# Second local layer: rotary halves exchanged by DMA instead of by a second projection

### What is the reference?

```python
qkv = h @ wqkv
q, k, v = jnp.split(qkv, 3, axis=-1)
q, k, v = (to_heads(q), to_heads(k), to_heads(v))
q = l2norm(q) * qs
k = l2norm(k) * ksc
def rotate_half(x):
    x1, x2 = jnp.split(x, 2, axis=-1)
    return jnp.concatenate([-x2, x1], axis=-1)
q = q * cos * scale + rotate_half(q) * sin * scale
k = k * cos / scale + rotate_half(k) * sin / scale
```

### Which lines change?

In the second local layer only (`l > 0`), TensorE no longer makes the second projection. ScalarE copies each chunk out of PSUM before it squares it. SP then issues four DMAs per chunk, of 32 partitions x 512 f32 (64 KB) each, SBUF to SBUF, which exchange the halves of the two heads. VectorE multiplies the exchanged copy by the sin table, one step later than it did before: chunk `j - 2` in step `j`, where it was `j - 1`. The cos product stays at `j - 1`. The host no longer packs `qkr1` (512 KB).

```diff
+        self.half_turned = [s.sb(f"loc_half_turned{i}", [P, T]) for i in range(2)]
...
+        self.by_dma = l > 0
...
+    def sync(self, sp):
+        u, h = self.u, D_L // 2
+        for j in range(self.NQ if self.by_dma else 0):
+            sp.wait_ge(self.raw_ready, j + 1)
+            if j >= 2:
+                sp.wait_ge(self.m_used, j - 1)
+            for lo in range(0, P, D_L):
+                for a, b in ((lo, lo + h), (lo + h, lo)):
+                    sp.dma_start(u.half_turned[j % 2][a:a + h, :], u.raw[j % 2][b:b + h, :]).then_inc(self.halves[j % 2], 16)
...
-            if j < self.NQ:
+            if j < self.NQ and not self.by_dma:
                 if j:
                     pe.wait_ge(self.m_used, j)
                 pe.matmul(bank[2], w(f"qkr{l}")[:, j * P:(j + 1) * P], u.hs[:, :],
...
+                if self.by_dma:
+                    if j >= 2:
+                        act.wait_ge(self.halves[j % 2], 64 * (j // 2))
+                    act.activation(u.raw[j % 2], bank[j % 2], ACT.Copy).then_inc(self.raw_ready, 1)
                 act.activation(u.sq[j % 2], bank[j % 2], ACT.Square).then_inc(self.sq_ready, 1)
...
-            n = j - 1
+            n = j - (2 if self.by_dma else 1)
             if 0 <= n < self.NQ:
                 name = "q" if n < CL else "k"
-                dve.wait_ge(self.m_ready, n + 1)
+                if self.by_dma:
+                    turned = u.half_turned[n % 2][:, :]
+                    dve.wait_ge(self.halves[n % 2], 64 * (n // 2 + 1))
+                else:
+                    turned = bank[2]
+                    dve.wait_ge(self.m_ready, n + 1)
```

More of the change, by code:

```diff
@@ L141, in packed_early @@
     for l in range(DEPTH):
-        rest |= {f"qkv{l}": 3 * INNER, f"qkr{l}": 2 * INNER} if l else {}
+        rest |= {f"qkv{l}": 3 * INNER} if l else {}
         rest |= {f"wo{l}": CL * P, f"w1{l}": 2 * HID, f"w2{l}": len(HID_CUTS) * P}
@@ L707, in __init__ @@
         self.k, self.l, self.u, self.before = k, l, u, before
+        self.by_dma = l > 0
+        self.raw_ready, self.halves = s.sem(f"loc{l}_raw_ready"), [s.sem(f"loc{l}_halves{i}") for i in range(2)]
         self.nm, self.tot = (s.sb(f"loc{l}_{n}", [P, self.NG, self.GH]) for n in ("nm", "tot"))
@@ L965, in vector @@
                                   ALU.max).then_inc(self.summed, 1)
-            n = j - 1
+            n = j - (2 if self.by_dma else 1)
             if 0 <= n < self.NQ:
                 name = "q" if n < CL else "k"
-                dve.wait_ge(self.m_ready, n + 1)
+                if self.by_dma:
[4 more added lines that the diff above has]
+                    dve.wait_ge(self.m_ready, n + 1)
                 if n >= 2:
                     dve.wait_ge(self.scaled_qk, n - 1)
-                dve.scalar_tensor_tensor(u.t2[n % 2], bank[2], w(f"{name}sp{l}"), w(f"sin_{name}"),
+                dve.scalar_tensor_tensor(u.t2[n % 2], turned, w(f"{name}sp{l}"), w(f"sin_{name}"),
                                          ALU.mult, ALU.mult).then_inc(self.m_used, 1)
+            n = j - 1
             if 0 <= n < self.NQ:
@@ L1054, in _ @@
                 k.load(sp)
+                for layer in layers:
+                    layer.sync(sp)
             @block.tensor
```

### What does the profiler show before the change?

One profiled execution on the slowest core, in us unless ns is written; L12 is line 12 of the kernel. 1 busy time (PEld: TensorE's weight loads), 2 busy tenths in 40 slices (PEclk: granted clock), 3 DMA queues, 4 the chain that ended last, 5 costly groups with the idle time before them and its releaser, 6 DMA issues. The chain is left out here.

```text
span 724.2 us, 7898 instructions; the slowest of 8 cores (718.4 to 724.2 us)
## 1 busy us (share of the span) xinstructions
PE 606.4 (84%) x2209; PEld 301.7 (42%) x2209; DVE 556.2 (77%) x1250; ACT 334.1 (46%) x616; POOL 258.8 (36%) x234
## 2 busy tenths in 40 slices
PE   4877979889997989978999998994878477977986
PEld 2434445535555554544444444332463133332332
DVE  3898799877879998455868552877735889999996
ACT  1437768452356785413231222652315767734540
POOL 0470432114742331100000000330011198998995
PEclk9997799776876777677999997997757769987887
DMA  8930000000000000050121000000040213352320
GB/s 242 351 128 0 1 2 1 0 1 1 0 2 1 1 1 1 1 160 3 44 88 54 33 1 0 1 0 1 0 117 0 62 44 85 95 127 57 61 58 14
DMA packets 8459, 33.31 MB, mean 46 GB/s; under 512 B 960, under 2 KB 1216, under 8 KB 7776
## 3 DMA queue, kind: packets, MB, share of 16 engines
q1 hardware_dynamic: 8416, 32.81, 16.4%
HBM read 32.48 MB, written 0.33 MB: 45 GB/s over the span
## 5 line engine op out<-in xcount | busy, mean ns | idle before, releaser
L2174 DVE TENSOR_TENSOR_SCAN s_ss_st<-s_ss_da,s_banks 128x512 f32<-128x512 f32 x64 | 74.6, 1207 | 1.1
L879 POOL TENSOR_TENSOR s_loc_work<-s_loc_work,s_loc_tot 128x384 f32<-128x384 f32 x32 | 27.9, 872 | 66.9 <-DVE s_loc_tot L1013 66.9
L448 POOL TENSOR_SCALAR s_exps<-s_exps,s_inv 128x512 bf16<-128x512 bf16 x32 | 22.7, 711 | 79.0 <-DVE s_inv L635 79.0
L552 ACT ACTIVATE s_exps<-s_scores 128x512 bf16<-128x512 bf16 x64 | 39.8, 627 | 15.2 <-DVE s_scores L440 15.1
L618 DVE TENSOR_SCALAR_CACHE_REDUCE s_scores<-s_att_s 128x512 bf16<-128x512 f32 x64 | 43.5, 680 | 0.7 <-PE s_att_s L510 0.3
L624 DVE TENSOR_SCALAR_CACHE_REDUCE s_junk<-s_exps 128x512 bf16<-128x512 bf16 x64 | 43.6, 681 | 0.0
L2210 POOL TENSOR_TENSOR s_ss_hc<-s_ss_st,s_ss_cs 128x512 f32<-128x512 f32 x32 | 40.9, 1278 | 7.1 <-DVE s_ss_st L2174 7.0
L2311 PE MATMUL s_banks<-s_hid,s_experts 128*128 128x512 f32 x64 | 35.2, 678 | 8.7 <-DVE s_norm_cen L2373 8.7
L1412 DVE TENSOR_TENSOR s_hid<-s_gate,s_u_ps 128x512 f32<-128x512 f32 x32 | 22.0, 686 | 25.2 <-PE s_u_ps L1331 21.8
L2024 PE MATMUL s_banks<-s_ss_hc,held_pack 128*128 128x512 f32 x64 | 37.6, 672 | 2.7 <-DVE s_ss_hc L2184 1.7
L2215 POOL TENSOR_TENSOR s_ss_hc<-s_ss_st,s_ss_cs 128x512 f32<-128x512 f32 x31 | 39.6, 1278 | 0.0
(11 more groups left out here) (461 smaller groups left out, 1494.5 us busy)
## 6 DMA issues: line engine op xcount, KB each, us to landing
s_ss_cs<-held_c SPq DMA_DIRECT2D x32, 256.0 KB, 4.2
s_experts<-in_moe SPq DMA_DIRECT2D x8, 768.0 KB, 5.1
held_pack<-in_pack SPq DMA_DIRECT2D x1, 4947.5 KB, 40.8
s_experts<-in_moe SPq DMA_DIRECT2D x8, 512.0 KB, 6.6
held_pack_early<-in_pack_early SPq DMA_DIRECT2D x1, 3050.0 KB, 26.4
held_pack_early<-in_pack_early SPq DMA_DIRECT2D x1, 1357.0 KB, 9.7
held_packb<-in_packb SPq DMA_DIRECT2D x1, 1320.2 KB, 14.2
held_pack_early<-in_pack_early SPq DMA_DIRECT2D x1, 1024.0 KB, 17.0
```

Source lines behind the costliest of these rows:

```text
L552: act.activation(self.ex[:, u % self.EXPS, :], self.sc[:, u % self.SCORES, :], ACT.Exp).then_inc(self.e_ready, 1)
L2174: dve.tensor_tensor_scan(self.st[:, r, c, way], self.da[:, u % self.DEEP, c, way], self.dbu[:, c, way], 0.0, ALU.mult, ALU.add).then_inc(s ...
```

### How long did it take before?

| what | value |
|---|---|
| time, 3 runs | 724.51 us median (724.51 to 746.54) |
| profiled execution, its own time | 725.96 us |
| its span on the slowest core (core 6) | 724.2 us |
| spans of the 8 cores | 718.4 to 724.2 us |
| busy over the span | PE 84%, DVE 77%, ACT 46%, POOL 36% |
| L747 starts, second layer (us) | 170.56, 174.69, 179.35, 183.49, 188.15, 192.29, 196.95 |
| 188 to 192 us, busy of 4.00 us | PE 4.00, DVE 2.88, ACT 2.03, POOL 2.87; granted clock 0.81 |
| 192 to 196 us, busy of 4.00 us | PE 4.00, DVE 3.02, ACT 1.12, POOL 3.43; granted clock 0.81 |
| GpSimd sum of the two products, L867, one | 1.26 us |
| VectorE product L972, one | 0.75 us |

### Did it help?

Run time went up by 1.0%.

The changed kernel took 732.86 us in its profiled execution and 733.79 us in another undisturbed one, where the kernel before took 724.5 to 725.1 us in undisturbed ones. The ratio is 1.0101, with a 95% interval from 1.006 to 1.0142. On a second chip, beside runs of the kernel before, it was 1.0119 (1.0072 to 1.0167). So the change costs about 1%. Two of the four runs of the changed kernel on the first chip and one of the four of the kernel before had one die at a lower clock and are left out of the ratio.

What follows compares the result with a forecast made beforehand. TensorE was taken as the limit, its second projection costing about 9.2 us. From 724.5 us, 1 us won in the steps and 2 us lost at the stage's end gave about 725.5 us, between 720.5 and 730.5 us.

Steps and rivals of the forecast that it cites:

- The fast case: Second local layer: GpSimd's delay hides in buffer slack, four serial steps each win most of 1.15 us; about 721.5 us.
- the steps of the stage: Second local layer's q and k chunks: 0.25 us won per pair of steps, 1 us in all.
- The end of the stage: Last sum comes a step later; V projection and L448 behind it wait for GpSimd, about 2 us lost.
- The short steps: Four 4.14 us steps: TensorE already waits 0.93 us for ScalarE, so nothing won; added copy costs about 0.5 us each.
- The long steps: Other four steps: TensorE serial, 1.15 us could go, but GpSimd's L448 lets L486 start only 0.25 us earlier per pair.
- The four DMAs, just hidden: Between ScalarE's copy and the sin product: 64 KB transfers have about 4.8 us; a 256 KB one landed in 4.2 us.
- The worst case named: DMAs landing near 6 us hold the sin product and GpSimd 1.2 us in four steps, giving 730 us.

### Why was the prediction wrong?

I predicted 725.5 us, between 720.5 and 730.5, practically no change. It came out at 732.9 and 733.8 us. (The fast case that I named adds up to 721.9 us, not to 721.5.)

Two steps failed. I put the steps of the stage at 1 us won, from GpSimd's new times laid on the old schedule of the other engines; they lost 2.9 us (34.0 against 31.2 us from the first to the last cos product), by waits for GpSimd at full clock and by a clock of 0.50. And I had no term for the clock at all. The end of the stage, which I put at 2 us lost, lost 2.8 us.

The main cause of the measured slowdown is the order of work in GpSimd's queue. The sin product now comes a step later, so GpSimd's sum of the two products starts only behind the norm's clamp. The sum (1.26 us) and the power (1.65 us) then stand between the clamp and the scaling of the bf16 attention's rows (L448), for whose result TensorE's transposes (L486) wait up to 2.5 us at a time. The kernel before, with nothing but that sum held back to the same place, was slower by 0.76% (0.45 to 1.06%), 725.73 against 720.75 us, where the whole change cost 1.19% (0.72 to 1.67%) on the same chip. The changed kernel with GpSimd's sum and power moved one step later in its queue took 42.3 to 46.4 us for the stage, where the change made it 54.9 us from 49.3 us. The row scaling itself had what it needed: the reciprocal that it reads was there at 174.21 us, and it started at 184.22 us, as the power ahead of it ended. (Before, a scaling also stood 6.7 us in the queue, ready at 176.88 and started at 183.55 us, but it ended 2.8 us before TensorE came to its rows.) The Trainium skill, "TensorE: Matmul & The Clock Gate", section "Architectural detail: the array is 16× 32×32, not 1× 128×128", says that each of GpSimd's cores takes its queue strictly first in, first out; the trace agrees, with that wait of 10 us.

Point by point:

- The short steps: I said that TensorE already waits 0.93 us for ScalarE's copy there, so that the removed matmul wins nothing and the added copy costs 0.5 us. This was a false reading. The 0.93 us was idle time of the weight load, not of the matmuls; in the same stretch TensorE's matmuls were busy 4.00 of 4.00 us. After the change short steps took 2.68 and 3.37 us instead of 4.14 while core 1 had a fast clock, and 4.60 us at 0.50. The added copy alone left the stage at 49.2 and 49.3 us at 0.81. So that term had 2 us of cost that was not there, and left out a gain.
- The long steps: I said that GpSimd makes L448 end just ahead of L486, so that a pair of steps wins 0.25 us and takes 8.55. That L448 would come late was right; that the rest stays where it was is the step that failed. Once TensorE's short steps shrink, it comes to L486 earlier and waits 2.4 us, and this wait moves everything behind it: L510, VectorE's L618, the clamp, the sin product and so the sum of the next pair. It is a loop, with its own period. At full clock the late sum makes it 8.40 us per pair against 7.38; after the change the pair with the 2.4 us wait on core 1 took 9.1 us at a mean clock of 0.87. At 0.81, with the second projection still made, the loop is hidden: a pair takes 8.80 us with it and without it. The changed kernel spent most of its steps at 0.50, where a pair took 10.08 us with TensorE busy throughout. So 8.55 us at 0.81 was neither borne out nor refuted; no core of the changed kernel ran the steps at that clock.
- The clock: the sum had no term for it, which is to say that it stays at 0.81. Instead it fell to 0.50 once TensorE had stood idle (busy 1.67 of 4.00 us from 172 to 176 us on core 2) with more than a quarter of its work in the stage gone (the second projection, 9.2 of 34 us before). On five cores of eight it stayed there from about 178 us or earlier until about 210 us. On the other three, waits came again at full clock in between: core 1 stayed at 0.50 from 187 to 210 us only, and cores 6 and 7 fell to it by 177 us, rose to full clock between 188 and 196 us and were at 0.50 again from 197 to 208 us. On a second chip six cores stayed at 0.50 and two rose in between. With the projection put back as an unused product and the sum as late, the clock was 0.81 again and the stage 53.2 us; with the late sum alone, at full clock, 49.2 us. With all of the change but GpSimd's work in the better order, four cores were at 0.50 from 188 to 200 us. So neither the gaps alone nor the lighter load alone kept it at 0.50 for the whole stage; what decides it is not shown further. The 0.81 of the kernel before fits what the Trainium skill, "TensorE: Matmul & The Clock Gate", section "Seeing it yourself", says of a limit to 13/16 for a whole die under dense matmuls on several cores; the trace agrees, with 0.81 on all eight cores from 176 to 192 us.
- The end of the stage, about 2 us lost: right in kind, somewhat low. Behind the last cos product the changed kernel took 20.9 us against 18.1 us. With the projection put back the clock in the steps was as before and so were the steps, and the end alone lost 3.9 us; there TensorE waited 1.79 us for a late row scaling, and the clock was low for 8 us (0.52 and 0.57) where it had been for 4 us (0.55). How much of it is the clock no run isolates.
- The four DMAs, just hidden: right: they landed in 2.0 us, the sin product waited for them once or twice per core, 0.2 to 0.9 us in all. I had taken 4.2 us from a larger transfer. The Trainium skill, "DMA: Bandwidth & Descriptors", section "Anatomy of one DMA — SWDGE (gpsimd) path", gives about 2.0 us as the fixed part of a DMA, for another issuing path than this one; the 2.0 us measured here lie at it.
- The worst case named, a late landing at 730 us, was the wrong one, and neither the slow side of the GpSimd loop nor a lower clock was among the cases. So the range ended too low.

What layer 0 lost in the first trace is 4.6 us at its end (312.6 against 308.0 us); the stage lost 5.6 us and the rest of the layer gave back 2.6 us at a higher clock. The rest of the 7 to 9 us is not settled. On the first chip layer 1's expert mixture took 103.7 us instead of 96.9, at a mean clock of 0.85 to 0.90 against 0.94, and 3.4 us came back later. On the second chip it took 98.6 us and the changed kernel was as far behind, but no trace of the kernel before was taken there. Its cores had a higher mean clock there (0.86 to 0.88, against 0.83 to 0.85 on the first chip), so they may have run the stage at full clock, as six of eight did in one execution elsewhere (42.7 to 44.1 us); the stage alone would then account for some 11 to 12 us, more than the 8.4 us measured. This is argued, not shown.

### What carries over to other kernels?

Work that is made to start later on an engine off the critical path delays everything behind it in that engine's queue, also work of another chain; before moving a consumer by a step, look for what stands behind it in each in-order queue and who waits for that. Then follow the new wait round until it comes back to its start, and set the period of that loop against what the busiest engine needs for the same work: the loop was hidden under TensorE's 8.80 us per pair at a clock of 0.81 and cost 1.02 us per pair at full clock (8.40 against 7.38). The overlap with the old schedule does not tell that. And taking work from a busy TensorE did not help here, since gaps opened in its stead and the clock fell to 0.50: a sum of times at the old clock leaves that out. Last, the idle time before a weight load is no idle time of the matmuls.

### What was not expected of the hardware?

The kernel before runs the same stage in 49.3 us on cores granted 0.81 and in 42.5 to 44.1 us on cores granted 1.00, with the same instructions; cores of one execution differed in this. The changed kernel was the only one that was granted 0.50 for some 30 us on end in this stage, on both chips and on most cores, with TensorE busy 24.00 of 24 us at that level (core 2, from 176 to 200 us): at 0.50 the two passes of the first projection take 2.07 us against 1.12 at 1.00. Layer 1's mixture, untouched by any of the edits, took 94 to 107 us on most cores and 113 to 115 us on four cores of two runs, granted 0.85 to 1.00 and 0.81 from 352 to 424 us, and no run showed what decides between them.
